# Routing arithmetic and the values over their sums move from VectorE to GpSimd, in an attention kernel with an expert layer

**Trace summary.** How to read it: one execution, slowest core, us unless ns; L and a number is a source line. 1 busy time by engine, 2 the same in 40 slices (tenths; PEclk the granted TensorE clock), 3 DMA queues, 4 the chain that set the end, 5 groups by cost and what they waited for, 6 DMA issues and landing times. The chain is left out here.

```text
span 3260.7 us, 63513 instructions
## 1 busy us (share of the span) xinstructions
PE 3008.0 (92%) x21035; PEld 1935.7 (59%) x21035; DVE 2555.3 (78%) x5844; ACT 2221.5 (68%) x4280; POOL 1591.5 (49%) x1396
## 2 busy tenths in 40 slices
PE   7999999999999999999999975999999999999950
PEld 4444444444444444444444435888888888888850
DVE  7888888888888888888888846676666776666769
ACT  3888888888787788888888754665556655555630
POOL 4456556565565565655656422333333333333434
PEclk8999999999999999999999987999999999999985
DMA  3545555433333332333333217778777778777859
GB/s 116 156 158 170 166 158 176 121 104 87 92 98 81 99 93 78 104 89 95 96 79 106 77 57 153 154 154 162 162 155 153 154 155 163 159 156 150 169 151 334
DMA packets 412529, 435.23 MB, mean 133 GB/s; under 512 B 223016, under 2 KB 313520, under 8 KB 412208
## 3 DMA queue, kind: packets, MB, share of 16 engines
q1 hardware_dynamic: 356144, 346.36, 42.9%
q0 software_dynamic: 51168, 67.68, 9.7%
q10 hardware_dynamic: 4896, 17.17, 1.3%
HBM read 183.93 MB, written 146.15 MB: 101 GB/s over the span
## 5 line engine op out<-in xcount | busy, mean ns | idle before, releaser
L1057 DVE TENSOR_REDUCE peak<-ps 128x1 f32<-128x512 f32 x2048 | 1338.4, 683 | 253.5 <-PE ps L710 253.2
L822 ACT ACTIVATE probs<-ps 128x512 f32<-128x512 f32 x2048 | 1125.5, 613 | 170.3 <-PE ps L720 161.6
L1352 POOL DMA_INDIRECT x<-out,token x270 | 434.7, 1610 | 748.5 <-ACT out L1427 623.3
L720 PE MATMUL ps<-stack 50*128 50x512 f32 x2048 | 782.3, 451 | 3.7 <-DVE peak L1057 3.0
L710 PE MATMUL ps<-stack 48*128 48x512 f32 x2048 | 751.4, 443 | 6.7 <-DVE peak L1057 4.1
L1366 PE MATMUL ps_hid<-x_hi,stack 128*128 128x512 f32 (+1 forms) x2304 | 689.8, 383 | 42.5 <-DVE x_lo L1467 29.8
L710 PEld LDWEIGHTS ps<-stack 48*128 48x128 f32 x2048 | 335.7, 188 | 451.3 <-issue 218.4
L738 PE MATMUL ps_pv<-probs,v 128*17 128x512 f32 x4096 | 543.8, 603 | 1.2 <-ACT probs L822 1.2
L1366 PEld LDWEIGHTS ps_hid<-x_hi,stack 128*128 128x128 f32 x2304 | 421.0, 189 | 131.2 <-issue 44.2
L558 POOL DMA_INDIRECT expert_rows<-row,slot x256 | 254.2, 993 | 403.1 <-DVE token L1037 318.7
L1481 DVE TENSOR_TENSOR hid<-ps_hid,act_in 128x512 f32<-128x512 f32 (+1 forms) x288 | 188.1, 656 | 322.2 <-ACT act_in L1413 321.7
(11 more groups left out here) (183 smaller groups left out, 4349.3 us busy)
## 6 DMA issues: line engine op xcount, KB each, us to landing
stack<-qk_hi SPq DMA_DIRECT2D x1020, 64.0 KB, 2.2
expert_rows<-blank SPq DMA_DIRECT2D x81, 520.0 KB, 3.9
probs<-in_L_ffn_W SPq DMA_DIRECT2D x144, 256.0 KB, 4.5
probs<-in_L_ffn_W SPq DMA_DIRECT2D x72, 512.0 KB, 5.9
raw_odd<-in_L_ffn_W SPq DMA_DIRECT2D x144, 256.0 KB
stack<-qk_lo SPq DMA_DIRECT2D x510, 64.0 KB, 2.2
quarters<-expert_rows SPq DMA_DIRECT2D x252, 128.0 KB, 6.1
xs<-in_L_attn_x SPq DMA_DIRECT2D x32, 512.0 KB, 4.2
```

Source lines behind the costliest of these rows:

```text
L720: pe.matmul(ps[it.bank(("cols", n))][:], k_stack[g][part, h, t * P:(t + 1) * P], q_stack[g][part, h, :], start=True, stop=True).then_inc(s ...
L822: act.activation(probs[:, j % RING, :], ps[it.bank(("cols", s * UNITS + j))][:], ACT.Exp, scale=SCALE).then_inc(s_exp, 1)
L1057: dve.tensor_reduce(peak[s % 2][:, u:u + 1], ps[it.bank(("rows", n))][:], AX.X, ALU.max, negate=True).then_inc(s_max, 1)
L1352: pool.indirect_dma_start(x1_dram, bass.IndirectOffsetOnAxis(ap=token[n % 2][:, t:t + 1], axis=0), out[n % 2][:, t, :], None, bounds_check ...
```

**Old kernel.**

| | value |
| --- | --- |
| time, median of 3 runs (lowest to highest) | 3265.13 us (3259.08 to 3277.99) |
| the profiled execution's own time, and its span | 3262.46 us, 3260.7 us |
| mean granted TensorE clock | 0.967 |
| busy over the span: TensorE, VectorE, ScalarE, GpSimd | 92%, 78%, 68%, 49% |
| busy from 600 to 700 us (inside attention): TensorE, VectorE, ScalarE, GpSimd | 97.26, 87.35, 80.77, 63.84 us of 100 |
| granted clock from 600 to 700 us | 1.00 |

**Task.**

```python
def _L0_attn_ref(x, w_qkv, w_proj, b_proj):
    qkv = (x @ w_qkv).reshape(b, s, 3, N_HEADS, HEAD_DIM)
    q, k, v = jnp.moveaxis(qkv, 2, 0)
    scores = jnp.einsum('bqhd,bkhd->bhqk', q, k) * SCALE
    attn = jax.nn.softmax(scores, axis=-1)
    out = jnp.einsum('bhqk,bkhd->bqhd', attn, v).reshape(b, s, d)
    return out @ w_proj + b_proj

def _L0_ffn_ref(hidden_states, Wg, W1, W2):
    cap = int(N * K * CF / E)
    logits = x @ Wg.T
    top_v, top_i = jax.lax.top_k(logits, K)
    gates = jax.nn.softmax(top_v, axis=-1)
    onehot = jax.nn.one_hot(flat_e, E, dtype=jnp.int32)
    pos = jnp.cumsum(onehot, axis=0) - 1
    pos_f = jnp.take_along_axis(pos, flat_e[:, None], axis=1)[:, 0]
    keep = pos_f < cap
    pos_safe = jnp.where(keep, pos_f, cap)
    exp_batches = jnp.zeros((E, cap, d), x.dtype).at[flat_e, pos_safe].set(x[tok], mode='drop')
    ...
x = _layernorm(x + _L0_attn_ref(x, ...), axis=-1)
x = _layernorm(x + _L0_ffn_ref(x, ...), axis=-1)
```

**Modification.** GpSimd takes over the multiplication of the summed values by the reciprocals of their sums (normalise), the counts per expert (count_experts), and the slots, three of the gates' operations and the token numbers (find_slots). VectorE keeps the reciprocals, the maxima, top two, one-hot, the sum of the own positions and the comparison with the capacity; it now waits for GpSimd's products ahead of that sum. GpSimd's work of an iteration is in a new order, and the rounds stand at other places in the list.

```diff
 ORDER = [
-    [0, 1, "xT", 2, "pv", 3],
-    [0, "x1T", 1, "pv", "peak3", 2, 3],
-    ["logit", 0, 1, "turn1", 2, 3, "pv"],
-    [0, 1, "qk0", 2, 3, "pv"],
-    [0, 1, "qk1", 2, 3, "logitT", "pv"],
-    [0, 1, "peak0", 2, 3, "pv"],
-    [0, 1, 2, "pv", "turn2", 3],
+    [0, 1, 2, "pv", 3, "xT", "x1T"],
+    [0, 1, "pv", 2, 3],
+    [0, "logit", "turn1", 1, 2, 3, "pv"],
+    ["peak3", 0, 1, "qk0", 2, 3, "pv"],
+    [0, 1, "qk1", 2, 3, "pv", "logitT"],
+    [0, 1, 2, "pv", 3, "peak0"],
+    [0, 1, 2, "turn2", "pv", 3],
     [0, "qk2", 1, 2, 3, "pv"],
     [0, 1, "qk3", 2, 3, "pv"],
     [0, 1, "v0", 2, 3, "pv"],
-    [0, "place", "peak1", 1, 2, "turn3", 3, "pv"],
-    [0, 1, "oT", 2, "pv", 3],
-    [0, 1, "proj0", 2, "pv", 3],
+    [0, 1, 2, "turn3", 3, "peak1", "pv"],
+    ["place", 0, 1, "oT", "pv", 2, 3],
+    [0, "proj0", 1, 2, 3, "pv"],
     [0, 1, "proj1", 2, 3, "pv"],
-    ["peak2", 0, "turn0", 1, 2, 3, "pv"],
-    [0, 1, "v1", 2, 3, "pv"],
+    [0, "turn0", 1, 2, 3, "pv"],
+    ["peak2", 0, 1, "v1", 2, 3, "pv"],
 ]
...
-        ROUTE = 28
-        COUNTED, LED = 15, 16
+        ROUTE = 16
+        HOT, LED, CARRIED = 10, 11, 14
+        COUNT = 13
+        COUNTED, SLOTTED = 5, 9
...
+                def normalise(g):
+                    name = f"turn{g}"
+                    if it.on(OFFSET[name]):
+                        pool.wait_ge(s_rsum, (b + OFFSET[name]) * GROUPS + (g + 1))
+                        pool.tensor_tensor(
+                            o[:, :, g * GP:(g + 1) * GP].rearrange("p t (h d) -> p t h d", h=HG),
+                            pv_t[:].rearrange("p (t h d) -> p t h d", t=TILES, h=HG)[:, :, :, 0:HD],
+                            rsum[:].rearrange("p (t h a) -> p t h a", t=TILES, a=1).to_broadcast([P, TILES, HG, HD]),
+                            ALU.mult).then_inc(s_o, 1)
+                def counted(n):
+                    pool.wait_ge(s_count, (b - 2) * COUNT + n)
+                def count_experts():
+                    pool.wait_ge(s_route, (b - 2) * ROUTE + HOT)
+                    pool.tensor_tensor(both[:], hot[:, 0:TILES, :], hot[:, TILES:, :], ALU.add).then_inc(s_count, 1)
+                    for t in range(1, TILES):
+                        counted(t)
+                        pool.tensor_tensor(count[:, t, :], count[:, t - 1, :], both[:, t - 1, :],
+                                           ALU.add).then_inc(s_count, 1)
+                    counted(COUNTED - 1)
+                    pool.tensor_tensor(row_count[:], count[:, TILES - 1, :], both[:, TILES - 1, :],
+                                       ALU.add).then_inc(s_count, 1)
+                def find_slots():
+                    wait_emptied(pool, s_free, it.emptied("place"))
+                    for k in range(TOPK):
+                        pool.tensor_tensor(hot_pos[:, k * TILES:(k + 1) * TILES, :], hot[:, k * TILES:(k + 1) * TILES, :],
+                                           pos_all[:], ALU.mult).then_inc(s_count, 1)
+                    pool.wait_ge(s_route, (b - 1) * ROUTE)
+                    pool.tensor_scalar(slot_f[:], chosen[:].rearrange("p k t -> p (k t)"), float(cap), None,
+                                       ALU.mult).then_inc(s_count, 1)
+                    counted(COUNTED + TOPK + 1)
+                    pool.tensor_tensor(slot_f[:], slot_f[:], pos[:], ALU.add).then_inc(s_count, 1)
+                    wait(pool, s_scatter, (b - 2) * (16 * TOPK * TILES))
+                    counted(SLOTTED)
+                    pool.tensor_tensor(slot_f[:], slot_f[:], over[:], ALU.add).then_inc(s_count, 1)
+                    counted(SLOTTED + 1)
+                    pool.tensor_copy(slot[:], slot_f[:]).then_inc(s_count, 1)
+                    pool.tensor_tensor(row[it.odd][:, :, C_G1], e_lead[:], g0[:], ALU.mult).then_inc(s_count, 1)
+                    pool.tensor_copy(row[it.odd][:, :, C_E0], chosen[:, 0, :])
+                    pool.tensor_copy(row[it.odd][:].bitcast(U32)[:, :, C_ID], token[:])
+                    counted(COUNT - 1)
+                    pool.tensor_tensor(row[it.odd][:, :, C_DIFF], g0[:], row[it.odd][:, :, C_G1],
+                                       ALU.subtract).then_inc(s_count, 1)
+                    counted(COUNT)
+                    pool.tensor_scalar(token[:], token[:], float(SEQ), None, ALU.add).then_inc(s_token, 1)
+                def scatter():
+                    pool.wait_ge(s_token, b - 1)
                     pool.wait_ge(s_fill, (b - 1) * (16 * EXPERTS) if it.filling else 16 * EXPERTS * per)
                     settle(pool, s_waited_pool)
...
+                if it.on(1) and b >= 0:
+                    split_x()
+                normalise(1)
+                if it.on(1) and b >= 0:
+                    split_qk(0)
+                    split_qk(1)
+                if it.on(-2):
+                    count_experts()
+                normalise(2)
+                if it.on(1) and b >= 0:
+                    split_qk(2)
+                    split_qk(3)
+                if it.on(1):
+                    add_values(0)
+                normalise(3)
+                if it.on(-2):
+                    find_slots()
+                    scatter()
                 if it.on(-1):
...
                                            ALU.subtract, ALU.mult).then_inc(s_x1, 1)
+                normalise(0)
                 if it.on(1):
                     add_values(1)
...
-                    pe.wait_ge(s_route, (b - 2) * ROUTE + COUNTED)
+                    pe.wait_ge(s_count, (b - 2) * COUNT + COUNTED)
                     pe.matmul(ps_m[:, 0:EXPERTS], before[:], row_count[:], start=True, stop=False)
                     last = pe.matmul(ps_m[:, 0:EXPERTS], ones[:], carry[:], start=False, stop=True)
...
                     dve.reciprocal(rsum[:], pv_t[:].rearrange("p (u d) -> p u d", d=32)[:, :, HD]).then_inc(s_rsum, 1)
-                    dve.wait_ge(s_rsum, beta * GROUPS + (g + 1))
-                    dve.tensor_tensor(
-                        o[:, :, g * GP:(g + 1) * GP].rearrange("p t (h d) -> p t h d", h=HG),
-                        pv_t[:].rearrange("p (t h d) -> p t h d", t=TILES, h=HG)[:, :, :, 0:HD],
-                        rsum[:].rearrange("p (t h a) -> p t h a", t=TILES, a=1).to_broadcast([P, TILES, HG, HD]),
-                        ALU.mult).then_inc(s_o, 1)
...
                 def route_chosen():
                     linked()
+                    wait(dve, s_count, (b - 2) * COUNT)
                     link(dve.tensor_copy(chosen[:], top_i[:, :, 0:TOPK].rearrange("p t k -> p k t")))
...
-                def route_both():
-                    linked()
-                    link(dve.tensor_tensor(both[:], hot[:, 0:TILES, :], hot[:, TILES:, :], ALU.add))
-                def route_count(t):
-                    linked()
-                    link(dve.tensor_tensor(count[:, t, :], count[:, t - 1, :], both[:, t - 1, :], ALU.add))
-                def route_total():
-                    linked()
-                    link(dve.tensor_tensor(row_count[:], count[:, TILES - 1, :], both[:, TILES - 1, :], ALU.add))
+                def route_lead():
                     link(dve.tensor_tensor(lead[:], top[:, :, 1], top[:, :, 0], ALU.subtract))
...
-                def route_own():
-                    wait_emptied(dve, s_free, it.emptied("place"))
-                    for k in range(TOPK):
-                        link(dve.tensor_tensor(hot_pos[:, k * TILES:(k + 1) * TILES, :],
-                                               hot[:, k * TILES:(k + 1) * TILES, :], pos_all[:], ALU.mult))
                 def route_pos():
-                    linked()
+                    dve.wait_ge(s_count, (b - 2) * COUNT + (COUNTED + TOPK))
                     link(dve.tensor_reduce(pos[:], hot_pos[:], AX.X, ALU.add))
 
-                def route_slots():
+                def route_over():
                     linked()
                     link(dve.tensor_scalar(over[:], pos[:], float(cap), float(FAR), ALU.is_ge, ALU.mult))
-                    link(dve.scalar_tensor_tensor(slot_f[:], chosen[:].rearrange("p k t -> p (k t)"), float(cap),
-                                                  pos[:], ALU.mult, ALU.add))
-                def route_sum():
-                    wait(dve, s_scatter, (b - 2) * (16 * TOPK * TILES))
-                    settle(dve, s_waited_dve)
-                    linked()
-                    link(dve.tensor_tensor(slot[:], slot_f[:], over[:], ALU.add))
 
                 def route_gates(n):
 
@@ -1025,26 +1064,14 @@
                         link(dve.tensor_scalar(e_sum[:], e_lead[:], 1.0, None, ALU.add))
                         return
                     linked()
-                    if n == 1:
-                        link(dve.reciprocal(g0[:], e_sum[:]))
-                    elif n == 2:
-                        link(dve.tensor_tensor(row[it.odd][:, :, C_G1], e_lead[:], g0[:], ALU.mult))
-                    else:
```

(29 more changed lines are left out.)

**Outcome.** New time over old: 0.9819, so faster.

The changed kernel takes 3204.76 us (median of 9 runs, 3202.36 to 3222.08) against 3267.33 us (10 runs): a ratio of 0.9819, 95% interval 0.9797 to 0.9841. That is 62.6 us less. The profiled execution took 3215.47 us, its span is 3213.7 us.

What follows compares the result with a forecast made beforehand. VectorE and TensorE, holding each other up through seven banks, were taken to bound attention; 1.6 us gained per sequence over about 33 iterations is 53 us, experts' stage untouched, giving 3212 us, range 3165 to 3262.

Steps and rivals of the forecast that it cites:

- hold each other up over the PSUM banks: Attention stage: no single engine limits; in 305 us VectorE waited 37.6 us for score matmuls.
- 5.8 us of VectorE's work per sequence: Attention stage: multiplications 2.07 us, counts and total 2.17 us, nine small operations 1.5 us leave VectorE, of 58.5 us.
- a good quarter of this: Attention stage: of 5.8 us leaving VectorE, 1.6 us per sequence is gained; most of the rest falls into TensorE's slack.
- The prediction's own sign of it: Where counts and total run on VectorE, TensorE waited 0.42 us for a maximum, so part lies on the path.
- The other sign that it named: Row scores' weight loads in attention: they waited 18.9 us in 305 us for VectorE's maxima.
- the wait for the x1 rows: TensorE's wait behind GpSimd's slots and scatter, 2.3 us in five sequences, expected to stay or grow a little.
- The four multiplications: Attention, per sequence: four of 518 ns, 2.07 us, leave VectorE; on GpSimd they cost an estimated 2.6 us.
- nine small operations at 1.5 us: VectorE, per sequence: nine operations of 150 to 190 ns each leave it, together an estimated 1.5 us.
- The way to the other side: GpSimd's chain to the x1 rows comes 2 us later, stalling TensorE at x1T; 3290 us; slower by over 0.5%: 0.11.
- The price of 280 ns: GpSimd, per sequence: sixteen small operations at the 280 ns of its smallest one, 4.5 us.

**Why the prediction was right, and what in it was not.**

The measured 3204.76 us lies 7 us below the forecast of 3212 us. The prediction said that VectorE and TensorE hold each other up over the PSUM banks, that 5.8 us of VectorE's work per sequence go to GpSimd, and that a good quarter of this, 1.6 us per sequence, is gained. Right was where most of the gain comes from and that VectorE's time is worth only a part of itself. Several terms behind the total were not right, and that the total came out so close is partly luck: their errors cancelled.

The length of a sequence in steady attention shows the parts best (median distance between the starts of one GpSimd operation from 300 to 1600 us, one profiled execution of each kernel). "Routing" is the counts, slots, gates and token numbers; "multiplications" are those of the summed values by their reciprocals; "old" and "new" are the order of rounds before and after the change.

| order | on GpSimd | us per sequence |
| --- | --- | --- |
| old | neither (the kernel before) | 58.49 |
| old | routing | 56.56 |
| old | routing and multiplications | 57.14 |
| old | routing, and fourteen routing operations again on VectorE, results unread | 57.62 |
| new | neither, the slots made in one go on VectorE | 57.89, but 63.5 to 64.6 in four of 21 |
| new | routing | 56.18 |
| new | routing and multiplications (the whole change) | 56.56 |
| new | routing, and fourteen routing operations again on VectorE, results unread | 57.14 |

**The main cause.** The routing arithmetic's move from VectorE to GpSimd makes the gain. Moved alone, in the old order of rounds, it took the kernel to 3220.33 us, a ratio of 0.9833 (0.9806 to 0.9861): 50 us, and 1.9 us per sequence, as much as the whole change. With the new order it took 3193.68 us, 0.9764 (0.9731 to 0.9798). What the new order adds, 0.4 us per sequence, the multiplications' move takes away again.

**The routing's gain has two parts.** With fourteen operations of the same forms put back on VectorE, their results unread, the old order went from 3220 to 3251 us, the new one from 3194 to 3235 us. So VectorE's time is up to 31 of the 50 us in the old order, and about 1.0 us per sequence in either order. The prediction's own sign of it holds: where counts and total ran on VectorE, TensorE waited 0.42 us for a maximum; this wait came to 9.0 us in 22 sequences before, was gone with the routing moved, and came back with the work (7.0 us in the old order, 9.2 us in the new). The other sign that it named, the weight loads of the row scores waiting for maxima, is no measure of it: from 300 to 1600 us they waited 84.5 us before and 90.8 us with the routing alone moved, which was 50 us faster.

What stays (0.7% in the old order, 0.9 us per sequence, with VectorE busy at least as long as before) is not VectorE's time. The trace shows one thing that can make it: before, TensorE waited about 0.4 us per sequence for the normalised x1 rows and 0.3 us for GpSimd's split of the next input. With the routing on GpSimd both waits were gone, and they stayed away when VectorE got its work back. The way from the position sums to the token numbers, after which the scatter and then the x1 rows come, had become shorter, 7.43 us before, 6.49 us with the routing moved and 6.51 us with the work back. The prediction had expected the wait for the x1 rows "to stay or to grow a little"; in the old order it went. That these waits are the whole remainder was not tried by itself.

**The four multiplications.** The sum counted them as 2.07 of 5.8 us that leave VectorE, part of the gain. Their move bought nothing. With them back on VectorE the new order took 3193.68 us, with them on GpSimd 3204.76 us; in the old order it was 3220 and 3230 us. The intervals of each pair still touch (0.9731 to 0.9798 and 0.9797 to 0.9841; 0.9806 to 0.9861 and 0.9837 to 0.9900), so the loss of some 10 us is likely, and a gain is not to be seen; the sequences are 0.4 us longer with the move in the new order and 0.6 us in the old. In the new order the trace names the price: one multiplication of 0.62 us stands in GpSimd's queue ahead of the split of the next input, and the first projection waits 0.67 us for that split in each sequence; with the multiplications on VectorE that wait is absent. In the old order the first projection waits 0.59 us in each sequence with the multiplications on GpSimd and not at all without; there the profile names a maximum, but the split ends 0.15 us ahead of its start, and which of the two it waits for was not separated.

**The sum of VectorE's time.** The prediction added durations and got 5.8 us (it took nine small operations at 1.5 us; ten left, listed with 1.7 us). VectorE's busy time per sequence fell by 3.6 us only: from 1123.98 of 1300 us, times 58.77 us, that is 50.8 us, to 1080.54 of 1300 us, times 56.80 us, that is 47.2 us. Small operations overlap on VectorE: a comparison, a slot operation and the next reduction start at 707.53, 707.60 and 707.68 us though each of the first two is listed with 0.16 us, so one is worth about 0.08 us. And about 1.1 us came back as longer remaining operations: the casts of the maxima went from 164 to 320 ns (four per sequence), the subtractions beside them from 178 to 224 ns (four), the carry of the counts from 156 to 432 ns (one).

**The rate.** A good quarter of 5.8 us was taken as gained. The runs with unread work on VectorE give a rate for what it was really freed of: in the old order 3.0 us more busy time (48.6 to 51.6 us) cost 1.04 us of period (56.86 to 57.90 us), about a third. With the removed routing's own 2.2 us (50.8 to 48.6 us) that would be an estimate of 0.8 us per sequence, or 25 of the 50 us.

**The order of rounds.** The prediction gave it no term. Wherever the scatter comes early enough, the new order makes a sequence 0.4 to 0.6 us shorter: 58.49 to 57.89 us with all work on VectorE, 56.56 to 56.18 us with the routing on GpSimd, 57.14 to 56.56 us with the multiplications as well, 57.62 to 57.14 us with the work put back. In the whole kernel it was worth 0.7% with the routing on GpSimd and, by itself, 8 us (3 to 18): there, in four of 21 sequences, a subtraction of 16 elements on VectorE lasted 3.8 us, held up by three GpSimd operations in a row, and the sequence took 5.6 to 6.7 us more. With the new order the weight loads of the row scores wait less for maxima (90.8 to 46.8 us with the routing on GpSimd).

**The way to the other side.** The prediction's strongest rival, a late scatter that stalls TensorE's transpose of the x1 rows, is a real mechanism. In the new order the transpose comes a pair earlier and the round that turns the counts into positions a chunk later, so the way from there to the scatter must be short. With all work on VectorE and reductions between the steps it took 6.6 us, the transpose waited 3.0 us per sequence, the sequence took 61.2 us and the kernel 3353 us, more than the 3290 us that the rival named. With the steps in one go it took 2.6 us and the sequence 57.9 us. It didn't happen in this change because the small operations run back to back on GpSimd, where the way took 3.9 us. The price of 280 ns for one such operation on GpSimd was too high as well: they took 185 to 256 ns.

**What to carry to other kernels.**

When several small moves are made in one change, measure them apart: here one of two moves made the gain and the other gave a little of it back. Before work goes to an engine with room, look at what stands behind it in that engine's queue, since a chain of small steps can get shorter there (no big operations in between) while one operation ahead of a waited-for result can make TensorE wait by its full length. Take the worth of freed time from starts on the engine, not from the sum of durations, and then expect only a part of it (here about a third). Where a few long stalls hide a small gain, compare the length of the undisturbed rounds too, not the total alone.

**What was not expected of the hardware.**

Small VectorE operations get stuck behind long GpSimd operations, and when some of them move away, others get stuck in their place. From the timeline of the kernel before, VectorE:

```profile
753.81 0.16 DVE L981 TENSOR_TENSOR count<-count,both 128x8 f32<-128x8 f32 x1
...
754.49 0.96 DVE L981 TENSOR_TENSOR count<-count,both 128x8 f32<-128x8 f32 x1
...
756.57 0.92 DVE L986 TENSOR_TENSOR row_count<-count,both 128x8 bf16<-128x8 f32 x1
```

and GpSimd:

```profile
754.14 1.29 POOL L542 TENSOR_TENSOR qk<-qk 128x512 f32<-128x512 f32 x1 [6.06 <-ACT qk L761]
...
756.18 1.29 POOL L546 TENSOR_TENSOR qk_lo<-qk,qk_hi 128x512 fp32r<-128x512 f32 x1
```

An addition of 8 elements takes 0.16 us when GpSimd is idle; begun inside a GpSimd operation it ends with it (754.49 + 0.96 = 755.45 beside 754.14 + 1.29 = 755.43 us; 757.49 beside 757.47 us). After the change the counts are gone from VectorE, and the cast takes their place:

```profile
740.21 0.74 DVE L1096 CAST peak_parts<-peak 128x16 fp32r<-128x16 f32 x1
```

It ends at 740.95 us, and GpSimd's operation of that moment at 740.91 us:

```profile
739.62 1.29 POOL L550 TENSOR_TENSOR qk_lo<-qk,qk_hi 128x512 fp32r<-128x512 f32 x1
```

The longest case came in the new order with all work on VectorE and the slots in one go: a subtraction of 16 elements was held over three GpSimd operations in a row and lasted 3.83 us. The maxima, which read PSUM, are not touched: their mean is 683 ns before and 682 ns after. The Trainium skill, "SBUF — State Buffer", section "SBUF: two separate sides", says that VectorE and GpSimd share one pair of SBUF ports which the first to start holds for its whole instruction, and that it concerns VectorE operations with two SBUF inputs or in a two-port mode; these traces agree, with the ends within 0.02 to 0.04 us of each other.

The price of such a small operation differs by less than half between the two engines: 204 ns for an 8-element addition on GpSimd against 0.16 us undisturbed on VectorE, and 622 against 426 ns (medians) for the multiplication of 256. The Trainium skill, "GPSIMD Engine Reference", section "Elementwise — side-by-side cycle accounting", gives a ratio of 1.96 for an addition of 2048 elements; no run here has that size, and at these sizes the ratios are 1.3 and 1.5.
